# Layer-0 expert routing of a two-layer kernel: transposed one-hot matrices compared on VectorE, first expert results taken earlier, search differences made ahead

## Chip, cores, metric

One core of one Trainium2 chip. The time is the device time in microseconds of one launch, median of the runs; beside it stands one profiled execution of the same program.

## What is computed

x is (2, 512, 128), 1024 tokens. Two layers follow each other, each an attention against 77 context rows and an expert feed-forward. The parts that the change touches are the feed-forward of layer 0 and the start of layer 1:

```python
# layer 0, experts choose their tokens: N = 1024, E = 8, k = N / E = 128
route_prob = softmax(xf @ Ws + bs, axis=-1).T
route_vals, routes = top_k(route_prob, k)               # for each expert its 128 best tokens
xin = xf[routes]
h = gelu(einsum('ekd,edf->ekf', xin, W1) + b1)          # F = 512
out = (einsum('ekf,efd->ekd', h, W2) + b2) * route_vals[..., None]
final = zeros((N, D)).at[routes.reshape(-1)].add(out.reshape(-1, D))
# x = x + final; then layer 1: one-head attention on LN(x), 32 experts of width 64 and a shared one
```

## The kernel before

Tokens lie as 8 tiles of 128 rows (`xs`). Five engines run their own instruction streams and meet at semaphores; the order in each stream is written out by hand, and on each engine it is the order of execution. SyncE issues most of the DMAs (SPq), GpSimd the indirect ones (POOLq). On VectorE `link(...)` issues an instruction and waits for its end.

After the layer-0 attention (until 75 us) the router's softmax gives `pr`, 8 tiles by 8 experts. What follows, by stages:

- **Search** (L1592 to L1625). The 128th largest probability of each expert is found digit by digit in base 8: 10 rounds, five on the upper 16 bits and five on the lower. In each VectorE makes 7 candidates (`cand`, L1601), compares all values with them (`cmp`, L1604), TensorE sums over partitions with a matrix of ones (L1098), VectorE keeps the candidates that at least 128 values reach (L1622) and takes the largest (L1625). While the counts are made, VectorE does odd pieces: parts of `gate_lo` and `up_lo`, the low parts of the layer-1 gate and up weights (whole minus high part, L1585, 272 columns a piece, 16 pieces in all, 6 of them here and 10 among the expert results). TensorE runs three filler products of 512 columns (`keep_clock`, L897), which compute nothing.
- **Ranks and slots** (L1111 to L1121, L1632 to L1636). Products with triangular matrices and matrices of ones give each chosen token its slot among the 128 of its expert. Nine fillers follow.
- **One-hot matrices** (L1641). For each of 8 experts and 8 tiles VectorE compares slot numbers with the token's slot: `S`. TensorE multiplies them with the token's probability (in three bf16 parts) and number: five columns (L1137, `slots_rows`). VectorE adds the two columns of the number (`idx`, L1649). GpSimd then gathers the 128 normalised rows of the expert from DRAM (L608, `fetch`). The probabilities of all experts are summed once at the end (L1658).
- **Experts**. TensorE turns the gathered rows (L1155), ScalarE copies them (L775), products with W1 (L1165), gelu on ScalarE, products with W2 (L1175). VectorE adds the bias (L1664) and weighs with the probability (L1668, L1672).
- **Back to the tokens**. Results of experts 0 to 4 are added into two tables in DRAM with indirect adds (`add_rows`, L620), even ones into `x_rows`, which holds x, odd ones into `s_rows`, which starts at zero. All 8 gathers stand ahead of the 5 adds in GpSimd's queue, and an add waits for the one before it on the same table. Experts 5 to 7 go back by TensorE: their one-hot matrices are turned there (L1147, three times 8 products, copied by ScalarE, L790) and multiplied with three bf16 parts of the weighed result (L1184, `scatter`, 12 short products each for two halves of the tokens). SyncE reads both tables back once their adds have landed. VectorE adds the scattered part to the rows of `s_rows` (L1682) and this to the rows of `x_rows` (L1684); the sum is x2.
- **Layer-1 scores**: turn of x2 (L1224), raw scores (L1230), softmax, turn of the probabilities (L1237), attend (L1243), each for two halves of the tokens. Then the router and the dense loop over 34 chunks of experts until the end.

Of the kernel before, what the change touches and what calls it, by code (L numbers as in the profile page):

```python
# [5 lines left out]
ALU = mybir.AluOpType  # L6
ACT = mybir.ActivationFunctionType
X = mybir.AxisListType.X
# [6 lines left out]
P = 128  # L15
# [18 lines left out]
FIRST_LO, ABOVE = 1, 40000  # L34
# [12 lines left out]
CUT = 8  # L47
DE = 5

KEEP = {"rows": 3, "fetch": 7, "x2": 2, "raw": 0, "turn": 3, "start": 8, "context": 2, "softmax": 8, "search": 3, "ranks": 9, "probs": 2, "norm3": 14, "zhi": 3}  # L50
# [4 lines left out]
def block_kernel(nc, x, ctx, ctx_t, cols, f_pair, f_head, row, w_kv, wq_t, w_out, w1, w2, b2, l1w, gate, up, down,  # L55
                 out):
    es = ExitStack()
    with es:
# [36 lines left out]
        digit_i = sb("digit_i", [P, NM], I32)  # L95
        digits = sb("digits", [P, HALF, NM], U16)
# [53 lines left out]
        s_rows = nc.dram_tensor("s_rows", (N, P), F32).ap()  # L150
        zero = sb("zero", [P, P])
        xb = sb("xb", [P, T, P])
        cand = sb("cand", [P, 2, NM, E0], U16)
        best = sb("best", [P, 3, NM + 1, E0], U16)
# [72 lines left out]
        up_hi = sb("up_hi", [P, CHS * P], F32R)  # L227
        z_hi = sb("z_hi", [P, N], F32R)
# [60 lines left out]
        ones_ready = sem("ones_ready")  # L289
# [63 lines left out]
        st_done = sem("st_done")  # L353
        idx_done = sem("idx_done")
        idx_ready = sem("idx_ready")
        ids_ready = sem("ids_ready")
# [5 lines left out]
        y2_ready = sem("y2_ready")  # L362
        zero_ready = sem("zero_ready")
# [12 lines left out]
        gate_split = sem("gate_split")  # L376
        mhi_ready = sem("mhi_ready")
# [42 lines left out]
        def _(sp):  # L420
# [22 lines left out]
            sp.wait_ge(zero_ready, 1)  # L443
# [27 lines left out]
        def _(pool):  # L471
# [8 lines left out]
            g.memset(ones16[:], 1.0).then_inc(ones_ready, 1)  # L480
# [9 lines left out]
            link(g.memset(neghalf[:], -0.5))  # L490
            g.memset(minus_mean[:], -1.0 / P)
# [16 lines left out]
            def first_rstd(a, b):  # L508
# [14 lines left out]
            g.iota(digit_i[:], [[1, NM]], base=1, channel_multiplier=0)  # L523
# [5 lines left out]
             .then_inc(ids_ready, 1)  # L529
            g.memset(zero[:], 0.0).then_inc(zero_ready, 1)  # L530
# [4 lines left out]
            for k in range(HALF):  # L535
                ins = g.tensor_scalar(digits[:, k, :], digit_i[:], float(1 << 3 * (HALF - 1 - k)), None, ALU.mult)
            link(ins)
            g.tensor_scalar(cand[:, 1], digits[:, 0, :].unsqueeze(2).broadcast_to([P, NM, E0]), float(FIRST_LO), None,
                            ALU.add)
            g.memset(best[:, 2], float(FIRST_LO))  # L540
            g.memset(best[:, 0:2], 0.0).then_inc(moe_consts_ready, 1)
# [69 lines left out]
            def add_rows(e):  # L611

                pool.wait_ge(y2_ready, e + 1)
# [32 lines left out]
        def _(act):  # L646
# [5 lines left out]
            act.wait_ge(consts_ready, 1)  # L652
# [110 lines left out]
            load_table(ACT.Gelu_apprx_tanh)  # L763
            for whole, hi, name in ((gs, gate_hi, "gate"), (us, up_hi, "up")):
# [3 lines left out]
            for t in range(T):  # L768
                a.activation(z[:, t, :], xs[:, t, :], ACT.Identity, bias=nmr[:, t:t + 1], scale=rstd[:, t:t + 1])\
                 .then_inc(zn_ready, 1)  # L770
# [16 lines left out]
            def st_copy(e):  # L787

                act.wait_ge(st_done, e - DE + 1)
                a.activation(ST[:, e - DE].rearrange("p t s -> p (t s)"), bank16(3), ACT.Copy).then_inc(ST_ready, 1)  # L790

            rows_turned(0)
            rows_turned(1)
            for e in range(E0):
                gelus(e)
                if 3 <= e < 3 + E0 - DE:
                    st_copy(e - 3 + DE)
                if e + 2 < E0:
                    rows_turned(e + 2)
# [41 lines left out]
            zcopy(1, 2)  # L841
            exps_1(0)
            probs_copy(0)
            z_pair(0)
# [45 lines left out]
        def _(pe):  # L890
# [8 lines left out]
            pe.wait_ge(ones_ready, 1)  # L899
            keep_clock(KEEP["start"], 6)  # L900

            pe.wait_ge(consts_ready, 1)
# [191 lines left out]

            for k in range(SEARCH):
# [9 lines left out]
                else:  # L1105
                    keep_clock(KEEP["search"], 6)

# [16 lines left out]
            keep_clock(KEEP["ranks"], 3)  # L1124

            pe.wait_ge(prp_ready, 1)
            pe.wait_ge(ids_ready, 1)
            pe.wait_ge(ident16_ready, 1)

            def slots_rows(e):  # L1130

                if e >= 2:
                    pe.wait_ge(idx_ready, e - 1)
# [7 lines left out]
            def st_turn(e):  # L1141

                pe.wait_ge(pv_sum, 2)
                if e > DE:
                    pe.wait_ge(ST_ready, e - DE)
                for t in range(T):
                    ins = tr(bank16(3)[:, P * t:P * t + P], S[:, t, e, :], ident16[:])  # L1147
                ins.then_inc(st_done, 1)

            def turn_rows(e):  # L1150

                pe.wait_ge(xg_in[e % 4], 16 * (e // 4 + 1))
                if e >= 2:
                    pe.wait_ge(xin_ready, e - 1)
# [24 lines left out]
            def scatter(b, e):  # L1179

                pe.wait_ge(yp_ready, e - DE + 1)
                for t in range(TB):
                    for part in range(3):
# [6 lines left out]
            keep_clock(KEEP["rows"], 6)  # L1190
            slots_rows(1)
            keep_clock(KEEP["rows"], 6)
# [7 lines left out]
            for e in range(E0):  # L1200
# [9 lines left out]
                if 2 <= e < 2 + E0 - DE:  # L1210
                    st_turn(e - 2 + DE)
                if e == DE + 1:
                    pe.wait_ge(ST_ready, E0 - DE)
                    scatter(0, DE)
# [723 lines left out]
```

## Time and profile before

| | us |
|---|---|
| median of 3 runs | 234.74 (234.47 to 235.84) |
| the profiled execution, its own time | 236.17 |
| its span, first to last instruction | 233.7 |
| TensorE busy | 210.4 (90%) |
| VectorE busy | 177.3 (76%) |
| ScalarE busy | 115.4 (49%) |
| GpSimd busy | 115.8 (50%) |

The span is 2.5 us shorter than the execution's own time, which includes what lies around the program. Busy time counts an engine's instructions, not its waits; fillers count as busy on TensorE. The mean granted TensorE clock of the span was 0.991 of full speed. All times below are microseconds from the first instruction of the profiled execution.

### The profile page before, as it was taken

What the parts mean: (1) busy time and instruction counts of PE and PEld (TensorE: products, weight loads), DVE (VectorE), ACT (ScalarE), POOL (GpSimd) and SP (SyncE); (2) the same over time, 40 slices, a digit from 0 to 9 for tenths busy, and PEclk for the clock granted to TensorE, in tenths of its full rate; (3) what the DMA queues carried; (4) which work ended last, traced back from release to release, by engine and by line L of the source; (5) the groups of instructions that cost most, each with busy time, mean ns of one, the idle gap of its engine ahead of it and who ended that gap; (6) DMA issues with size and microseconds to landing.
All of it is one profiled execution on the core that took longest, in us unless ns stands there. A gap on an engine that the chain in (4) does not pass through costs nothing.

```text
span 233.7 us, 4177 instructions
## 1 busy us (share of the span) xinstructions
PE 210.4 (90%) x1425; PEld 158.5 (68%) x1425; DVE 177.3 (76%) x551; ACT 115.4 (49%) x230; POOL 115.8 (50%) x135
## 2 busy tenths in 40 slices
PE   7789999999989656889997897889999999999984
PEld 2576688888889322459996655758777777777752
DVE  2699798899862888897865865997999855766674
ACT  2079485465434950006891216569555555444450
POOL 5377759958983000274770241201067767767700
PEclk9999999999999999999999799999999999999999
DMA  4907672000003991011237000000000000001001
GB/s 115 343 25 173 254 289 95 1 4 0 0 0 65 429 359 52 0 36 45 31 29 191 3 0 0 3 1 1 0 0 3 1 0 0 0 12 36 0 0 45
DMA packets 11560, 15.43 MB, mean 66 GB/s; under 512 B 885, under 2 KB 10261, under 8 KB 10901
## 3 DMA queue, kind: packets, MB, share of 16 engines
q1 hardware_dynamic: 10417, 13.81, 18.0%
q0 software_dynamic: 976, 0.85, 2.4%
q10 hardware_dynamic: 148, 0.52, 0.6%
q8 instruction: 11, 0.18, 0.3%
q14 instruction: 8, 0.07, 0.1%
HBM read 12.74 MB, written 2.42 MB: 65 GB/s over the span
## 4 chain that ended last, share of the span: by engine, by line
PE 55%; DVE 24%; DMA 7%; POOL 5%; issue 4%; ACT 3%; DVEq 0%; POOLq 0%; ACTq 0%
PE ps L1294 6%; PE ps L1296 6%; PE ps L1295 6%; PE ps L1349 3%; DMA xs<-in_x_dram 3%; PE ps L1334 3%; PE ps L1346 3%; PE ps L1347 3%; PE ps L1050 3%; PE ps L1165 3%; PE ps L1013 2%; DVE region L1641 2%; DMA x_rows<-region,idx 2%; DVE sm L1511 2%; DVE cmp L1604 2%
## 5 line engine op out<-in xcount | busy, mean ns | idle before, releaser
L641 POOL TENSOR_TENSOR hw_lo<-hw,hw_hi 128x512 fp32r<-128x512 f32 x28 | 35.5, 1293 | 21.8 <-ACT hw_hi L865 21.8
L884 ACT ACTIVATE sg<-ps 128x512 f32<-128x512 f32 x34 | 20.1, 595 | 31.0 <-PE ps L1296 26.4
L1845 DVE TENSOR_TENSOR hw<-region,ps 128x512 f32<-128x512 f32 x32 | 21.1, 686 | 14.7 <-PE ps L1334 13.1
L897 PE MATMUL ps<-ones 128*128 128x512 bf16 x91 | 25.1, 405 | 1.0 <-POOL ones L480 1.0
L1832 DVE TENSOR_TENSOR region<-sg,ps 128x512 f32<-128x512 f32 x34 | 23.1, 681 | 3.0 <-PE ps L1296 2.7
L865 ACT ACTIVATE hw_hi<-hw 128x512 fp32r<-128x512 f32 x32 | 18.9, 623 | 1.9 <-DVE hw L1845 1.8
L1050 PE MATMUL ps<-U,region 128*128 128x128 f32 x160 | 19.2, 275 | 0.2 <-ACT region L725 0.2
L574 POOL TENSOR_TENSOR region<-region,rc 128x1024 f32<-128x1024 f32 x8 | 15.3, 1917 | 8.1 <-DVE rc L1512 8.1
L1050 PEld LDWEIGHTS ps<-U,region 128*128 128x128 f32 x160 | 18.6, 192 | 0.4 <-issue 0.4
L1346 PE MATMUL ps<-hw_hi,dn_lo 128*128 128x512 f32 x34 | 17.2, 506 | 0.0
L725 ACT ACTIVATE region<-ps 128x512 f32<-128x512 f32 x16 | 8.7, 595 | 14.8 <-PE ps L1037 14.8
L503 POOL TENSOR_SCALAR veps<-mv 128x4 f32<-128x4 f32 (+3 forms) x8 | 1.9, 232 | 27.3 <-DVE mv L1409 23.4
L1294 PE MATMUL ps<-z_hi,gate_hi 128*128 128x512 f32 x33 | 13.9, 422 | 0.5 <-DVE xs L1712 0.5
L1349 PE MATMUL ps<-hw_lo,dn_hi 128*128 128x512 f32 x34 | 13.6, 401 | 0.8 <-DVE hw_lo L1850 0.6
L1294 PE MATMUL ps<-z_hi,up_hi 128*128 128x512 f32 x33 | 13.0, 394 | 1.1 <-DVE region L1832 1.1
L897 PEld LDWEIGHTS ps<-ones 128*128 128x128 bf16 x91 | 8.2, 102 | 7.9 <-issue 1.7
L1347 PE MATMUL ps<-hw_hi,dn_hi 128*128 128x512 f32 x34 | 13.4, 395 | 0.0
L775 ACT ACTIVATE wv<-ps 128x128 f32<-128x128 f32 x8 | 2.2, 278 | 22.5 <-PE ps L1155 22.4
L1500 DVE TENSOR_REDUCE mx<-ps 128x12 f32<-128x924 f32 (+1 forms) x16 | 12.5, 780 | 1.1 <-PE ps L1017 1.1
L1511 DVE TENSOR_REDUCE sm<-region 128x16 f32<-128x1232 f32 x8 | 11.4, 1431 | 2.4 <-ACT region L716 2.0
L1504 DVE TENSOR_TENSOR region<-ps,mx 128x924 f32<-128x924 f32 (+1 forms) x16 | 12.8, 800 | 0.5
L1296 PE MATMUL ps<-z_hi,gate_lo 128*128 128x512 f32 x33 | 12.9, 391 | 0.0
(313 smaller groups left out, 551.0 us busy)
## 6 DMA issues: line engine op xcount, KB each, us to landing
w1s<-in_w_dram SPq DMA_DIRECT2D x1, 2048.0 KB, 7.7
w2s<-in_w_dram SPq DMA_DIRECT2D x1, 2048.0 KB, 12.9
dn<-in_down_dram SPq DMA_DIRECT2D x1, 1088.0 KB, 8.8
gs<-in_gate_dram SPq DMA_DIRECT2D x1, 1088.0 KB, 5.0
us<-in_up_dram SPq DMA_DIRECT2D x1, 1088.0 KB, 7.4
wk<-in_w_kv_dram SPq DMA_DIRECT2D x1, 512.0 KB, 4.6
wqT<-in_wq_t_dram SPq DMA_DIRECT2D x1, 512.0 KB, 8.0
xs<-in_x_dram ACTq DMA_DIRECT2D x1, 512.0 KB, 7.3
```

The costliest lines, as they stand in the source:

```text
L641: g.tensor_tensor(hw_lo[:, n % 3, :], hidden(n), hw_hi[:, n % 3, :].bitcast(F32), ALU.subtract)\
L865: a.activation(hw_hi[:, n % 3, :], hidden(n), ACT.Copy).then_inc(hwhi_ready, 1)
L884: a.activation(sg[:, n % 2, :], bank(gate_bank(n)), ACT.Silu).then_inc(sg_ready, 1)
L897: mm(bank(b), ones16[:], ones16[:].unsqueeze(1).broadcast_to([P, 4, P]), start=True, stop=True)
L1050: ins = mm(bank(6 + s, 0, P), pT[:, s, c, :], U[:, b, c, :], start=(c == 0), stop=(c == NC - 1))
L1294: mm(to, hi[:, w], z_hi[:, r], start=True, stop=False)
L1296: return mm(to, lo[:, w], z_hi[:, r], start=False, stop=True)
L1346: mm(bank(6), dn_lo[:, w], hw_hi[:, k, :], start=(c == 0), stop=False)
L1347: mm(bank(6), dn_hi[:, w], hw_hi[:, k, :], start=False, stop=False)
L1349: mm(bank(6), dn_hi[:, w], hw_lo[:, k, :], start=False, stop=(c == CH)).then_inc(dn_done, 1)
L1832: v.tensor_tensor(hu[:, n % NHU, :], sg[:, n % 2, :], bank(up_bank(n)), ALU.mult).then_inc(hu_ready, 1)
L1845: v.tensor_tensor(hw[:, m % NHW, :], hu[:, n % NHU, :], bank(4 + m % 2), ALU.mult).then_inc(hw_ready, 1)
```

## The change

Eight edits go together.

1. The candidates are no longer made in each round. While TensorE counts, VectorE makes the differences between the values and the multiples of the coming digit (`pre`, 448 values of 16 bits), and the next compare sets these against what has been found. Digits found are summed, not taken as a maximum; the values are raised by a base so that no difference falls below zero.
2. The low parts of the gate and up weights are made by TensorE (identity times whole minus high part, 12 parts of up to 384 columns) and copied by ScalarE (`low_part`, `low_copy`): 8 in rounds 2 to 9 in place of fillers, 4 after the ranks in place of the nine. ScalarE also takes three small additions and copies (`k1T`, `c1`, `M1`), and makes the rows for DRAM between these copies.
3. The probabilities are summed expert by expert, behind each row number.
4. The 64 rows of slot numbers are turned once by TensorE (`turn_slots`), copied by ScalarE, stored to DRAM (16 KB), and those of experts 5 to 7 are read back to all 128 partitions (`sr`, 768 KB). ScalarE issues both transfers and waits for the first. VectorE compares them with a column of slot numbers: one instruction of 1024 values for each of the three experts. The turns and copies of one-hot matrices are gone.
5. Bias times probability is made ahead (`bias_rows`); weighing is then one instruction (`weigh_rows`). The first two are placed among the one-hot matrices of the last expert.
6. GpSimd's order is six gathers, add 0, gather 6, add 1, gather 7, adds 2 to 4.
7. The rows read back are added to each other first, the scattered part last. A scatter follows the parts of its result one by one, and of the second half of the tokens two scatters stand in the score stage.
8. In the score stage the second half's turn and raw scores stand later, and fillers are distributed anew.

```diff
             for k in range(SEARCH):
-                cur, nxt, cnd = best[:, 2 if k == HALF else k % 2], best[:, (k + 1) % 2], cand[:, int(k == HALF)]
+                cur, nxt = found(k), best[:, (k + 1) % 2]
...
-                else:
-                    link(v.tensor_tensor(cnd, cur[:, 0, :].unsqueeze(1).broadcast_to([P, NM, E0]),
-                                         digits[:, k % HALF, :].unsqueeze(2).broadcast_to([P, NM, E0]), ALU.add))
...
+                else:
+                    v.tensor_tensor(cmp[:], pre[:, k % 2], cur[:, 0, :].unsqueeze(1).unsqueeze(1).broadcast_to([P, NM, T, E0]),
+                                    ALU.is_ge).then_inc(cmp_ready, 1)
...
+                elif k < SEARCH - 1:
+                    link(v.tensor_tensor(pre[:, (k + 1) % 2], half[:].unsqueeze(1).broadcast_to([P, NM, T, E0]),
+                                         digits[:, (k + 1) % HALF].unsqueeze(2).broadcast_to([P, NM, T, E0]), ALU.subtract))
                 dve.wait_ge(cnt_done, k + 1)
...
+            def low_part(n):
+
+                j, c0, c1_ = LOW[n]
+                whole, hi = ((gs, gate_hi), (us, up_hi))[j]
+                to, r = bank(n % 2, 0, P * (c1_ - c0)), slice(P * c0, P * c1_)
+                pe.wait_ge(split_hi, j + 1)
+                if n >= 2:
+                    pe.wait_ge(gate_split, n - 1)
+                mm(to, neg_r[:], hi[:, r], start=True, stop=False)
+                mm(to, ident[:], whole[:, r], start=False, stop=True).then_inc(low_done, 1)
...
-            keep_clock(KEEP["ranks"], 3)
+            low_part(8)
+            low_part(9)
+            low_part(10)
+            low_part(11)
...
+            act.wait_ge(sr_done, 1)
+            a.activation(sr16[:], bank(1, 0, P, T * E0), ACT.Copy).then_inc(sr_ready, 1)
+            act.wait_ge(sr_ready, 1)
+            act.dma_start(sr_dram.rearrange("o (r k) -> (o r) k", k=P), sr16[:]).then_inc(sr_stored, 16)
+            act.wait_ge(sr_stored, 16)
+            late = sr_dram.rearrange("o (t e k) -> o t e k", t=T, e=E0)[:, :, DE:E0, :]
+            act.dma_start(sr[:], late.broadcast_to([P, T, LATE, P])).then_inc(sr_in, 16)
             rows_turned(0)
             rows_turned(1)
...
-            for e in range(E0):
+            for e in range(6):
                 fetch(e)
-            for e in range(DE):
+            add_rows(0)
+            fetch(6)
+            add_rows(1)
+            fetch(7)
+            for e in range(2, DE):
                 add_rows(e)
...
+                v.tensor_reduce(pv[:, e:e + 1], bank(2 + e % 2, at, 3), X, ALU.add).then_inc(pv_sum, 1)
...
+            bias_rows(0)
+            one_hot(7, 0, 3)
+            row_numbers(6)
+            weigh_rows(0)
+            one_hot(7, 3, T)
+            bias_rows(1)
+            weigh_rows(1)
+            row_numbers(7)
+            bias_rows(2)
+            bias_rows(3)
+            def turned_one_hot(e):
+
+                dve.wait_ge(sr_in, 16)
+                v.tensor_scalar(ST[:, e - DE], sr[:, :, e - DE, :], slot_col[:], None, ALU.is_equal).then_inc(ST_ready, 1)
+
+            for e in range(2, E0):
+                weigh_rows(e)
+                if e + 2 < E0:
+                    bias_rows(e + 2)
+                if 2 <= e < 2 + LATE:
+                    turned_one_hot(e - 2 + DE)
...
             turn_x2(0)
-            keep_clock(KEEP["x2"], 6)
+            scatter(1, DE + 1)
             raw_scores(0)
-            turn_x2(1)
-            keep_clock(KEEP["probs"], 6)
-            raw_scores(1)
+            scatter(1, DE + 2)
             keep_clock(KEEP["raw"], 6)
             turn_probs(0)
+            turn_x2(1)
             keep_clock(KEEP["turn"], 6)
             attend_1(0)
+            raw_scores(1)
             keep_clock(KEEP["norm3"], 6)
```

The fillers of "raw", "turn" and "norm3" go from 0, 3 and 14 to 4, 1 and 8.

## Rows read from the trace of the kernel before

**Rows 1.** Timeline of GpSimd (POOL), 20 to 22 us: start us, us, what, [idle before].

```profile
21.43 2.81 POOL L546 TENSOR_TENSOR M_lo<-M,M_hi 128x1232 fp32r<-128x1232 f32 x1 [0.84 <-ACT M_hi L686]
```

**Rows 2.** Timeline of VectorE (DVE), search, row numbers, first weighing.

```profile
87.27 0.43 DVE L1585 TENSOR_TENSOR gate_lo<-gs,gate_hi 128x272 fp32r<-128x272 f32 x1
87.83 0.22 DVE L1622 SCALAR_TENSOR_TENSOR best<-ps,cand 128x56 uint16<-128x56 f32 x1
...
88.38 0.22 DVE L1601 TENSOR_TENSOR cand<-best,digits 128x56 uint16<-128x56 uint16 x1
88.63 0.39 DVE L1604 TENSOR_TENSOR cmp<-code,cand 128x448 bf16<-128x448 uint16 x1
...
103.64 0.22 DVE L1649 TENSOR_SCALAR idx<-ps 128x1 int32<-128x1 f32 x1 [0.25 <-PE ps L1137]
...
110.68 0.24 DVE L1658 TENSOR_REDUCE pv<-ps 128x4 f32<-128x12 f32 x2
110.95 0.29 DVE L1664 TENSOR_TENSOR region<-ps,b2s 128x128 f32<-128x128 f32 x1
```

**Rows 3.** Chain of waits, 95 to 145 us: start us, us, what.

```profile
97.17 1.88 DVE region L1641 x11
...
108.07 0.25 PE ps L1137 x4
...
112.52 0.45 PE ps L1147 x8
...
120.74 4.48 DMA x_rows<-region,idx
...
125.23 2.75 DMA xs<-x_rows
...
128.08 0.70 DVE xs L1684
...
130.23 1.67 PE ps L1230 x8
```

**Rows 4.** Timeline of TensorE (PE): a count, fillers, expert products, first turn of x2.

```profile
89.07 0.38 PE L1098 MATMUL ps<-cmp,ones 128*128 128x56 bf16 x8 [0.63 <-DVE cmp L1604]
...
95.95 2.10 PE L897 MATMUL ps<-ones 128*128 128x512 bf16 x9
...
103.88 1.13 PE L1165 MATMUL ps<-wv,w1s 128*128 128x128 f32 x8 [0.27 <-ACT wv L775]
...
128.91 0.63 PE L1224 MATMUL ps<-ident,xs 128*128 128x128 f32 x4 [2.01 <-DVE xs L1684]
```

**Rows 5.** Timeline of ScalarE (ACT): the first copy of gathered rows.

```profile
103.45 0.28 ACT L775 ACTIVATE wv<-ps 128x128 f32<-128x128 f32 x1 [18.42 <-PE ps L1155]
```

**Rows 6.** DMA issues: out<-in, queue, count, KB each, median us to landing.

```profile
z_rows<-z SPq DMA_DIRECT2D x1, 512.0 KB, 4.4
...
wqT<-z_rows,idx POOLq DMA_INDIRECT x8, 2.5
...
cl<-in_cols_dram SPq DMA_DIRECT2D x1, 19.0 KB, 1.8
```

**Rows 7.** Timeline of GpSimd: gathers and indirect adds.

```profile
107.46 0.94 POOL L608 DMA_INDIRECT wqT<-z_rows,idx  x1 [0.69 <-DVE idx L1649]
...
111.04 0.94 POOL L608 DMA_INDIRECT wqT<-z_rows,idx  x1 [1.19 <-DVE idx L1649]
112.28 1.63 POOL L620 DMA_INDIRECT x_rows<-region,idx  x1 [0.31 <-issue]
...
116.45 1.55 POOL L620 DMA_INDIRECT x_rows<-region,idx  x1 [0.65 <-issue]
...
120.74 1.64 POOL L620 DMA_INDIRECT x_rows<-region,idx  x1 [0.65 <-issue]
```

**Rows 8.** Windows: stretch, us, then each engine's busy us, PEclk, DMA share, GB/s.

```profile
131.00:132.00 1.00, 1.00 (x7) 1.00 (x7) 0.45 (x2) 0.00 (x0) 0.56 (x1) 0.50 0.00 0
...
134.00:135.00 1.00, 1.00 (x11) 1.00 (x11) 0.97 (x9) 0.36 (x1) 0.00 (x0) 0.99 0.00 0
```

More of the change, by code:

```diff
@@ L33 @@
 SEARCH, HALF = 10, 5
-FIRST_LO, ABOVE = 1, 40000
+BASE, FIRST_LO, ABOVE = 7 << 12, 1, 40000
 NM = 7
@@ L46 @@
 CATCH_UP = 14
-CUT = 8
+LOW = [(0, 3 * c, min(3 * c + 3, 17)) for c in range(6)] + [(1, 3 * c, min(3 * c + 3, 17)) for c in range(6)]
+LOW_AT = 2
 DE = 5
-KEEP = {"rows": 3, "fetch": 7, "x2": 2, "raw": 0, "turn": 3, "start": 8, "context": 2, "softmax": 8, "search": 3, "ranks": 9, "probs": 2, "norm3": 14, "zhi": 3}
+KEEP = {"rows": 3, "fetch": 7, "x2": 2, "raw": 4, "turn": 1, "start": 8, "context": 2, "softmax": 8, "search": 3, "ranks": 9, "probs": 2, "norm3": 8, "zhi": 3}
 NHU, NHW = LEAD + 3, 3
@@ L227, in block_kernel @@
         up_hi = sb("up_hi", [P, CHS * P], F32R)
+        with ExitStack() as before:
+            sr = before.enter_context(nc.sbuf_tensor("sr", [P, T, LATE, P], BF16))
         z_hi = sb("z_hi", [P, N], F32R)
@@ L288, in block_kernel @@
         ctx_rstd = sem("ctx_rstd")
-        ones_ready = sem("ones_ready")
         x_stats = sem("x_stats")
@@ L763, in _ @@
             load_table(ACT.Gelu_apprx_tanh)
+            act.wait_ge(l1k_done, 1)
+            a.activation(k1T[:], bank(3, 0, BJ), ACT.Identity, bias=cl[:, 5:6]).then_inc(l1k_ready, 1)
             for whole, hi, name in ((gs, gate_hi, "gate"), (us, up_hi, "up")):
@@ L1139, in slots_rows, with turn_slots @@
                 ins.then_inc(idx_done, 1)
[L1141 to L1148, printed above, removed]
+            def turn_slots():
+                pe.wait_ge(gate_split, len(LOW))
+                tr(bank(1, 0, P, T * E0), slot[:].rearrange("p t e -> p (t e)"), ident[:]).then_inc(sr_done, 1)
             def turn_rows(e):
                 pe.wait_ge(xg_in[e % 4], 16 * (e // 4 + 1))
+                if e == 0:
+                    pe.wait_ge(gate_split, 11)
                 if e >= 2:
@@ L1179, in scatter @@
             def scatter(b, e):
-                pe.wait_ge(yp_ready, e - DE + 1)
-                for t in range(TB):
-                    for part in range(3):
+                for part in range(3):
+                    pe.wait_ge(yp_ready, 3 * (e - DE) + part + 1)
+                    for t in range(TB):
                         ins = mm(bank(3 + b, P * t, P), ST[:, e - DE, TB * b + t, :], yp[:, e - DE, part, :],
@@ L1189, in _ @@
             slots_rows(0)
-            keep_clock(KEEP["rows"], 6)
+            keep_clock(2, 6)
             slots_rows(1)
-            keep_clock(KEEP["rows"], 6)
+            turn_slots()
             slots_rows(2)
@@ L1209, in _ @@
                     slots_rows(6 + e)
-                if 2 <= e < 2 + E0 - DE:
-                    st_turn(e - 2 + DE)
                 if e == DE + 1:
+                    pe.wait_ge(pv_sum, E0)
                     pe.wait_ge(ST_ready, E0 - DE)
                     scatter(0, DE)
-            scatter(0, DE + 1)
+            for e in range(DE + 1, E0):
+                scatter(0, e)
             scatter(1, DE)
-            scatter(1, DE + 1)
-            scatter(0, DE + 2)
-            scatter(1, DE + 2)
             def turn_x2(b):
```

201 lines of the change are left out of this document (107 added, 94 removed).

## The prediction, made before the changed kernel ran

> **What bounds the kernel now.** I read the page's head first, then the chain of waits between 95 and 145 us, then each engine's timeline there. The profiled span is 233.7 us. Until 78 us nothing changes but GpSimd's tables: five products and one more table of 56 values instead of 7, and a column of slot numbers. They lie ahead of an instruction that waited 0.84 us for ScalarE [rows 1]. I cost them at nothing. Uncovered they would be some 0.8 us on GpSimd alone, ahead of a product that the third tile of scores needs only some 5 us later. After 146 us the dense loop follows whatever comes before it at a fixed distance, so the change is decided between 78 and 137 us.
>
> Four stretches stand in the chain. First the search: ten rounds in which VectorE compares, TensorE counts, VectorE decides [rows 2]. Then the one-hot matrices on VectorE, 11 in 1.88 us, 0.171 each; the PE count for the seventh expert still waits for them at 108.07 [rows 3]. Then expert products with the turning of one-hot matrices between them (0.45 us a turn) [rows 3]. From 118 us on TensorE isn't the bound: the last indirect add starts on GpSimd at 120.74, lands 4.48 us later, the rows are read back in 2.75, and VectorE's add at 128.08 releases the turn of x2 [rows 3]. Turn, raw scores (1.67 at 130.23), softmax and attend follow, through which the chain runs nearly without slack [rows 3].
>
> **The change, part by part.** Times are on the clock of the profiled run, minus meaning earlier.
>
> Search. `cand` (L1601) is gone from nine of ten rounds (not from round 5, which hasn't one): from its start at 88.38 to the compare at 88.63 is 0.25 us, all on the chain: 9 x 0.25 = **-2.25** [rows 2]. The subtraction made ahead (448 values of 16 bits, the compare's shape, 0.39) takes the place of the low-weight piece (0.43, begun 87.27), after which the engine was free at 87.70 and the count arrived at 87.83 [rows 2]. So it is hidden. Were it at one value a cycle like the fp32 piece (272 values in 0.43), about 0.6, it would cost 0.1 a round; were there no overlap, 0.39 a round, more than the gain. I take hidden, by the compare's row.
>
> Low weights. They move from VectorE to TensorE and ScalarE: per part one fp32r and one fp32 product of 384 columns. Eight records of 128 fp32 columns (two a product) end 0.95 us apart in flow, 0.119 each (busy 1.13 with the last one's drain) [rows 4], so 384 fp32 columns cost 2 x 0.33; nine fillers of 512 columns take 2.10 [rows 4], 0.23 each, so 384 fp32r columns cost 0.17. A part is 0.84 against 0.70 for the three fillers it replaces. Before a count TensorE idled 0.63 [rows 4]; less 0.25 and 0.14 it still idles 0.24. Nothing. But four parts stand after the ranks in place of nine fillers: 3 x 0.84 + 0.58 = 3.1 against 2.1. The fillers began at 95.95, so parts end at 95.95 - 2.25 + 3.1 = 96.8, while the first one-hots are ready at 97.17 - 2.25 + 8 x 0.171 = 96.3. The first row numbers come at about 97.3, and VectorE reaches them at 96.8: **+0.5** (bounds 0 and 1.0). ScalarE's copies fit: it sat idle 18.42 us before 103.45 [rows 5].
>
> Row numbers. Each now has a reduction behind it, 0.12 to 0.13 us (two in 0.24) [rows 2]. Six precede the seventh expert's matrices: 0.78. VectorE waited for such numbers anyway, 0.25 us at 103.64 [rows 2] and less at the next, which absorbs some: **+0.5** (bounds 0.3 and 0.8). Expert products after 108.07 are thus 2.25 - 0.5 - 0.5 = **1.25 earlier**.
>
> Slot rows. One transposition, then a 16 KB store by ScalarE, on which ScalarE waits, then a broadcast of 768 KB in 768-byte pieces. Behind these waits stands the copy of the first gathered rows (103.45, now about 102.1). The transposition should end near 98.9; ScalarE's copy takes 0.3; a 19 KB transfer lands in 1.8 [rows 6]; with 0.4 to issue the second it is free at 101.5. Slack 0.6: nothing, and up to 0.7 if the store took 3 us. The broadcast: 512 KB in 512-byte rows took 4.4 [rows 6], so 768 KB about 6, landing at 107.5; its reader comes at 112. Three turns leave TensorE, 3 x 0.45 = 1.35 [rows 3]: real, but off the path, as the products already end early enough. The VectorE compare that replaces them (1024 values) lies between 0.3 and eight single ones, 1.4, where the low weights' 0.79 were.
>
> The Trainium skill (DMA: Bandwidth & Descriptors, "Anatomy of one DMA") says 2.0 us plus bytes over 436 GB/s; the broadcast would then land in an estimated 3.8 us. No run here shows this shape.
>
> Early y and the adds. The first weighing of rows comes after the seventh expert's matrices: 108.07 - 1.25 = 106.8, then bias 0.32 and weighing 0.32 (0.29 for 128 values, 110.95) [rows 2], three one-hots 0.51, row number and reduction 0.26: 108.2, GpSimd at 108.5, where the first add stood at 112.28 [rows 7]. That is 3.8 earlier, but GpSimd's queue is in order, and two gathers now lie among the adds. An add 1.63, a gather 0.94, and 0.3 before each [rows 7]: two pairs are 6.3, so add 2 starts at 114.85 against 116.45: 1.6 earlier only. Same-table adds are 4.29 apart (116.45 to 120.74) [rows 7]: add 4 at 119.1, landed 123.6, read back 126.4. Gather 7 lands 2.5 after 113.6 [rows 6], at 116.1, about when TensorE wants it. **x2** was ready at 128.78. Now two adds of 0.7 follow the read-back instead of one (the scattered part was added before it): 126.4 + 0.1 + 1.4 = 127.9. Net **-0.9** (bounds -2.2 and +0.3). TensorE's scatters end near 122.9, not late.
>
> Score stage. TensorE idles from 122.9 to 128, 5 us in place of 2.01 [rows 4]. Before, the clock was granted at 0.50 (the lower level, 1.2 GHz) between 131 and 132 and back at 0.99 in 134 to 135 [rows 8], 5 us after work resumed. Raw scores took 1.67 in it [rows 3]. Now a scatter of 12 short products stands between turn and raw scores (0.7, or 1.3 at the lower clock), later than the copy it overlaps (0.6): raw scores start about 0.7 to 0.8 later. Taking the second batch's raw scores from between gives 0.3 back, so attend comes **+0.4** later relative to x2 (-0.2 if the clock stays full, +1.8 if it stays low to the end).
>
> Sum: -2.25 + 0.5 + 0.5 gives -1.25; queue and extra add turn it to -0.9; +0.4 leaves **-0.5**: 235.7 for a profiled execution, whose own 236.17 lies 1.43 over the median. From the median 234.74: **234.2 us**.
>
> **The rivals.**
> - *Search gain carried through*, 232.5: x2 and clock costs are absent and 2.2 of the search saving arrives. For it: the adds start 3.8 us earlier, and had add 2 to wait only for its table it could start at 112.8. Against it: GpSimd's in-order queue. 0.22.
> - *Low clock to the end of the score stage*: +1.8 in place of +0.4, 235.6. For it: idle time more than doubled. Against: dense work follows. 0.13.
> - *Slower: the broadcast stands ahead of the gathers.* It starts at 101.7, gather 3 is issued near 102.6 and wanted near 107.9. If gathers waited for it, everything slips by its landing past 107.9; a 768 KB transfer of 8.5 us gives +2.3 from there, 236.5; at 6 us it costs nothing. Against: rows of 512 bytes at 4.4 us. 0.12.
> - *Subtraction not hidden* (the change doesn't do what it says): 0.39 x 8 against 2.25, 236.0. 0.04.
> - *GpSimd held off by VectorE's long compares*: up to 1.4 on add 2, 235.6. Against: a gather took 0.94 beside running one-hots (107.46) as without them (111.04) [rows 7]. 0.05. The Trainium skill (GPSIMD Engine Reference, "Key points") says that the two share their SBUF interfaces and contend in two-port modes; by this rule this rival would hold, and the trace speaks against it.
> - The forecast: 0.44.
>
> **How the numbers follow.** The forecast's own range is 233.2 to 235.2. Carried-through lies below it, the slower cases above: 232.3 to 236.3 leaves about 2 in 10 out. A measurement here tells about 1% (2.3 us) from no change. Faster by more needs the first rival and some luck in its terms: 0.18. Slower by more is the broadcast's upper part or two mishaps together: 0.09. Within: 0.73.
>
> **What would show it.** Search rounds 0.25 shorter, compare following the reduction; a wait of about 0.5 before the first row number; the first add near 108.5, add 2 near 114.9 with GpSimd busy before it; last add near 119; x2 about 0.9 earlier; the lower clock through the turn of x2 and the scatters. I am wrong if add 2 starts by 113, if gathers land later than 2.5 us, or if ScalarE reaches its first row copy after TensorE's turn.

## The result, and the profile after

| | us | ratio to the kernel before |
|---|---|---|
| before, on the same chip | 234.87 (4 runs) | |
| after | 238.88 (4 runs, 237.04 to 239.56) | 1.0163, 95% interval 1.0122 to 1.0204 |
| after, the profiled execution | 238.27, span 236.5 | |

The kernel became slower by 1.6%, where 0.2% faster had been forecast and 236.3 us was the end of the range. The span grew by 2.8 us. In all tables "us" is the median of all runs of a kernel, while the ratios leave out the few runs in a slower state of the chip, so the two need not agree to the last tenth. Follow the new trace in the prediction's order.

The search, on VectorE's timeline of after (columns as in [rows 2]): one round, the one long round, and the first row number.

```profile
78.93 0.39 DVE L1645 TENSOR_TENSOR cmp<-pre,best 128x448 bf16<-128x448 uint16 x1
79.24 0.39 DVE L1654 TENSOR_TENSOR pre<-high,digits 128x448 uint16<-128x448 uint16 x1
79.87 0.22 DVE L1657 TENSOR_SCALAR best<-ps 128x56 uint16<-128x56 f32 x1 [0.24 <-PE ps L1147]
80.12 0.27 DVE L1661 TENSOR_REDUCE best<-best 128x8 uint16<-128x64 uint16 x1
80.42 0.39 DVE L1645 TENSOR_TENSOR cmp<-pre,best 128x448 bf16<-128x448 uint16 x1
...
81.91 0.39 DVE L1645 TENSOR_TENSOR cmp<-pre,best 128x448 bf16<-128x448 uint16 x1
...
83.20 0.22 DVE L1657 TENSOR_SCALAR best<-ps 128x56 uint16<-128x56 f32 x1 [0.60 <-PE ps L1147]
...
83.75 0.39 DVE L1645 TENSOR_TENSOR cmp<-pre,best 128x448 bf16<-128x448 uint16 x1
...
97.74 0.22 DVE L1685 TENSOR_SCALAR idx<-ps 128x1 int32<-128x1 f32 x1 [0.46 <-PE ps L1190]
```

A round takes 80.42 - 78.93 = 1.49 us, before 1.66: 0.17 saved, not 0.25. The subtraction lies within the wait for the count. One round takes 1.84 (81.91 to 83.75). The one-hot matrices begin at 95.40, before at 97.17 [rows 3]; 0.5 of these 1.77 us is an earlier start of the search in this execution. The stall before the first row number is 0.46, as forecast. So far only the search has brought less than forecast. Then ScalarE, GpSimd and TensorE, each on its timeline:

```profile
99.63 0.51 ACTq L827 DMA_DIRECT2D sr_dram<-sr  x1
101.40 0.40 ACTq L830 DMA_DIRECT2D sr<-sr_dram  x1
102.37 0.28 ACT L812 ACTIVATE wv<-ps 128x128 f32<-128x128 f32 x1 [2.77 <-PE ps L1206]
```

```profile
101.27 0.94 POOL L618 DMA_INDIRECT wqT<-z_rows,idx  x1 [0.48 <-DVE idx L1685]
103.05 0.95 POOL L618 DMA_INDIRECT wqT<-z_rows,idx  x1 [0.84 <-DVE idx L1685]
104.75 0.95 POOL L618 DMA_INDIRECT wqT<-z_rows,idx  x1 [0.74 <-DVE idx L1685]
108.25 0.95 POOL L618 DMA_INDIRECT wqT<-z_rows,idx  x1 [2.55 <-DVE idx L1685]
110.41 1.63 POOL L630 DMA_INDIRECT x_rows<-region,idx  x1 [1.21 <-DVE region L1698]
...
116.84 1.57 POOL L630 DMA_INDIRECT x_rows<-region,idx  x1 [0.30 <-issue]
...
122.55 1.55 POOL L630 DMA_INDIRECT x_rows<-region,idx  x1 [2.27 <-DMA x_rows<-region,idx]
```

```profile
107.20 0.33 PE L1206 MATMUL ps<-ident,wqT 128*128 128x128 f32 x1 [1.65 <-DMA wqT<-z_rows,idx]
...
109.04 2.05 PE L1216 MATMUL ps<-wv,w1s 128*128 128x128 f32 x8
```

The broadcast is issued at 101.40, in the middle of the issue of gather 2 (101.27). The view of the gathers' line, restricted to that one and then to gather 3, gives their landing times; all eight took 2.5 to 3.0 us in the trace of before. The third view is that of the broadcast.

```profile
L618 POOL DMA_INDIRECT wqT<-z_rows,idx x1: 944/944/944, 101.3 to 101.3; - x1
...
DMA to landing us min/median/max: 5.9/5.9/5.9
```

```profile
L618 POOL DMA_INDIRECT wqT<-z_rows,idx x1: 947/947/947, 103.1 to 103.1; - x1
...
DMA to landing us min/median/max: 5.6/5.6/5.6
```

```profile
L830 ACTq DMA_DIRECT2D sr<-sr_dram x1: 397/397/397, 101.4 to 101.4; - x1
...
DMA to landing us min/median/max: 5.6/5.6/5.6
```

Gather 2 lands at 107.2, and TensorE, which has nothing else in its order, stops for it: the turn at 107.20 waited 1.65 us "<-DMA wqT<-z_rows,idx". Before, the same turn ran at 106.48 without a wait. Row number 5 stands behind it in TensorE's queue, so GpSimd waits 2.55 us before gather 5, where it waited 0.69 before [rows 7]. The first add starts at 110.41: 1.9 earlier than before (112.28), but 1.9 later than forecast (108.5). The windows of after (columns as in [rows 8]) show two more things:

```profile
105.00:106.00 1.00, 0.56 (x5) 0.36 (x4) 0.84 (x6) 0.38 (x2) 0.69 (x1) 1.00 1.05 267
106.00:107.00 1.00, 0.00 (x0) 0.00 (x0) 0.00 (x0) 0.00 (x0) 0.00 (x0) 1.00 0.65 204
...
109.00:110.00 1.00, 1.00 (x8) 1.00 (x9) 0.96 (x7) 0.00 (x0) 0.19 (x1) 0.50 0.10 29
...
133.00:134.00 1.00, 1.00 (x6) 1.00 (x6) 0.00 (x0) 0.00 (x0) 0.58 (x1) 0.50 0.07 16
134.00:135.00 1.00, 1.00 (x9) 1.00 (x9) 0.22 (x2) 0.00 (x0) 0.00 (x0) 0.50 0.00 0
```

Between 105 and 106 the DMA engines are full (share 1.05); in the next microsecond not one compute engine works. Two microseconds after TensorE resumes, its granted clock is 0.50 for three microseconds, and the expert product at 109.04 takes 2.05 instead of 1.14. It is 0.50 again through the score stage, still at 134 to 135, where before it was back at 0.99 [rows 8].

The chain of waits of after, from the second add to x on (it answers to the lower part of [rows 3]):

```profile
116.84 4.98 DMA x_rows<-region,idx
...
122.55 3.59 DMA x_rows<-region,idx
...
126.15 2.75 DMA xs<-x_rows
...
129.03 0.70 DVE xs L1744
...
129.75 0.70 DVE xs L1749
...
130.59 1.09 PE ps L1272 x4
131.68 1.28 PE ps L1235 x12
132.96 1.74 PE ps L1278 x8
```

x2 is ready at 130.45, before at 128.78: +1.67. Attend's result is used at 139.87, which is 9.42 after x2, where it was 137.21, 8.43 after: +0.99. These two are 2.66 of the 2.8 us. The second add to x landed in 4.98 us, and the last one had to wait for it.

### The profile page after: what moved, and what is told of

Its sections match the earlier page's. It is cut to its first block, busy times and chain, and to the rows that moved or that the text cites. A ratio compares the mean times of both kernels' runs of the same rounds, so it can differ in the third digit from the quotient of the medians.

```text
span 236.5 us, 4145 instructions
## 1 busy us (share of the span) xinstructions
PE 213.6 (90%) x1393; PEld 163.8 (69%) x1393; DVE 173.7 (73%) x540; ACT 118.7 (50%) x244; POOL 117.0 (49%) x137
## 4 chain that ended last, share of the span: by engine, by line
PE 54%; DVE 21%; issue 7%; DMA 7%; POOL 7%; ACT 3%; SPq 1%; DVEq 0%; POOLq 0%; ACTq 0%
PE ps L1342 6%; PE ps L1344 5%; PE ps L1343 5%; DMA x_rows<-region,idx 4%; PE ps L1397 3%; PE ps L1382 3%; PE ps L1394 3%; PE ps L1395 3%; PE ps L1087 3%; POOL wqT L618 2%; PE ps L1050 2%; DMA wk<-in_w_kv_dram 2%; DVE sm L1559 2%; PE ps L1147 2%; POOL region L584 2%
## 5 line engine op out<-in xcount | busy, mean ns | idle before, releaser
L934 PE MATMUL ps<-ones 128*128 128x512 bf16 x46 | 13.9, 438 | 1.0 <-POOL ones L489 1.0
L1343 PE MATMUL ps<-z_lo,gate_hi 128*128 128x512 f32 x33 | 12.9, 391 | 0.0
L1344 PE MATMUL ps<-z_hi,up_lo 128*128 128x512 f32 x33 | 12.9, 390 | 0.0
```

What stands on the lines that cost most here:

```text
L1343: mm(to, hi[:, w], z_lo[:, r], start=False, stop=False)
L1344: return mm(to, lo[:, w], z_hi[:, r], start=False, stop=True)
```

## The experiments

Theory 1: the broadcast's bytes stand among the gathers, and TensorE waits. Theory 2: the longer idle time before x2 keeps the clock low through the score stage. Theory 3: the thinned fillers between row-number products (the change has two and none, before three and three) cost. Each ratio is to the kernel before on the same chip, with its 95% interval; kernels of one paragraph ran on one chip.

**Part 4 taken out, and part 4 alone; TensorE filled ahead of x2.** a_turns is the changed kernel with TensorE's turns and ScalarE's copies again in place of the slot rows:

```diff
-                v.tensor_scalar(ST[:, e - DE], sr[:, :, e - DE, :], slot_col[:], None, ALU.is_equal).then_inc(ST_ready, 1)
...
+                for t in range(T):
+                    ins = tr(bank16(3)[:, P * t:P * t + P], S[:, t, e, :], ident16[:])
```

> The changed kernel with the transposed one-hot matrices made on TensorE again: three times 8 turns and three ScalarE copies instead of the slot rows' turn, store and broadcast. Theory 1, the broadcast holds up the gathers that are in flight with it: in the changed kernel gathers 2, 3 and 4 landed 5.9, 5.6 and 4.1 us after issue; here all land in 2.5 to 3.0, TensorE no longer waits 1.65 us before it turns the rows of expert 2, its clock stays at 1.0 between 108 and 113 us, the first indirect add starts near 108.5 and x2 is ready near 128.3. Time 235.0 to 236.3. Rival A, the order of adds and gathers on GpSimd and the score stage make the loss: the gathers land sooner, but the time stays at 238 or more, since adds end as late as before.

b_bcast is the kernel before with the opposite exchange.

> The kernel before with the broadcast part alone: slot rows turned, stored and broadcast by ScalarE, compared on VectorE behind the weighing of experts 2 to 4, no turns of one-hot matrices on TensorE. Three semaphores are merged into one to make room, which moves nothing. Theory 1: gather 2 is issued within 0.5 us of the broadcast and lands after 5 to 6 us instead of 2.5, TensorE waits 1 to 2 us for it, and the time is 236.5 to 238.5. Rival B, the broadcast is harmless and saves TensorE 1.35 us of turns: 233.5 to 235.

a_fill is the changed kernel, with TensorE kept busy while it waits for x2:

```diff
...
+            scatter(1, DE + 1)
+            scatter(1, DE + 2)
+            keep_clock(8, 6)
...
             turn_x2(0)
-            scatter(1, DE + 1)
+            keep_clock(KEEP["x2"], 6)
             raw_scores(0)
-            scatter(1, DE + 2)
```

> The changed kernel with TensorE kept busy while it waits for x2: the two scatters of the second half of the tokens stand ahead of the turn of x2 again, followed by 8 fillers, and 2 fillers stand between turn and raw scores. Theory 2, idle time of 3.85 us and the scatters between turn and scores cost the score stage about 1 us through the lower clock: clock 1.0 from 129 to 137 us, from x2 ready to the end of attend 7.2 to 7.5 us instead of 9.3, time 236.5 to 237.8. Rival: the clock falls all the same or the stage is bound by VectorE, no change, 238.9.

a_turns_fill has both (six fillers).

> Both edits together, with 6 fillers. If the two theories are right and their costs add, 233.3 to 235; if either is wrong, 236 or more.

| kernel | us | ratio |
|---|---|---|
| a_turns | 236.89 | 1.0083 (1.0051 to 1.0116) |
| b_bcast | 238.21 | 1.0111 (1.0068 to 1.0154) |
| a_fill | 237.43 | 1.0126 (1.0052 to 1.0200) |
| a_turns_fill | 237.33 | 1.0098 (1.0068 to 1.0128) |

Part 4 alone costs 1.1% (its gathers 2 to 4 landed in 5.4, 5.7 and 4.2 us), and without it half of the loss is gone, though a_turns stayed above its expected 235.0 to 236.3. Filling did not help beyond what the intervals can tell. Where it went is in a_fill's windows:

```profile
130.00:132.00 2.00, 1.74 (x14) 1.24 (x13) 1.42 (x8) 0.60 (x1) 0.94 (x2) 1.00 0.00 0
132.00:134.00 2.00, 0.99 (x6) 0.26 (x3) 1.15 (x5) 0.00 (x0) 0.69 (x1) 1.00 0.00 0
134.00:136.00 2.00, 0.70 (x3) 0.70 (x4) 1.93 (x7) 0.46 (x1) 0.00 (x0) 0.77 0.00 0
136.00:138.00 2.00, 2.00 (x11) 1.81 (x10) 1.18 (x8) 1.19 (x2) 1.15 (x2) 0.50 0.00 0
```

The clock stays full to 134 now, but TensorE is busy for only 1.69 of the four microseconds from 132 to 136, and the clock is down by 136 instead: the low stretch was moved, not removed (x2 to attended 9.6 us). a_fill also shows what of the late x2 is not the broadcast: its gather 2 took 6.0 us, but its second add to x landed in 3.5 us instead of 4.98, and x2 was ready at 129.57 instead of 130.45. So some 0.9 of the 1.67 us in the profile of after goes with that one slow landing, whose cause no run shows.

a_turns was still 0.8% slow. Its windows show the clock down while the seven fillers ahead of the first gathered rows ran, and on TensorE's timeline these took 3.07 us (1.67 in l2_nolink below, at full clock, and also in after itself):

```profile
101.00:102.00 1.00, 1.00 (x3) 0.30 (x2) 1.00 (x10) 0.00 (x0) 0.52 (x2) 0.50 0.26 66
102.00:103.00 1.00, 1.00 (x4) 0.41 (x3) 0.60 (x4) 0.00 (x0) 0.45 (x1) 0.50 0.01 0
```

```profile
100.80 3.07 PE L930 MATMUL ps<-ones 128*128 128x512 bf16 x7
```

**The parts one after another, without the broadcast.** All have three and three fillers. l1_search is the kernel before with parts 1 and 2; l2_early_y adds parts 3, 5 and 6, and of part 7 the scatter that follows the parts of its result; a_turns_rows is a_turns with the fillers; a_turns_rows_add also adds the scattered part before the rows of x are back.

```diff
             slots_rows(0)
-            keep_clock(2, 6)
+            keep_clock(KEEP["rows"], 6)
             slots_rows(1)
...
+            keep_clock(KEEP["rows"], 6)
```

> The kernel before with edits 1 and 2 alone (differences made ahead, low weights on TensorE and ScalarE); one-hot matrices turned on TensorE, adds, weighing, scatters, score stage and all fillers but the nine after the ranks as before. Theory: rounds of 1.49 us as in the changed kernel instead of 1.66, the first one-hot matrix 1.3 to 1.8 us earlier, the first row number 0.5 us late behind the four low parts, everything after it earlier by about 1.0, x2 ready near 127.8. Time 233.7 to 234.6. Rival: TensorE's thinner work lets its clock fall between 98 and 104 us and gives the gain back: 235 to 236.

> The same with edits 3, 5 and 6 as well (probabilities summed expert by expert, bias ahead, two weighings among the last one-hot matrices, gathers 6 and 7 among the adds). Theory: the first add starts 1.5 to 3 us earlier than with edits 1 and 2 alone, but the third one waits for GpSimd behind two gathers, 6.4 us after the first, so the last add gains 0.5 to 1.5 us over l1_search: 233 to 234.2. Rival: the in-order queue gives nothing, time as l1_search or above it.

> a_turns with three fillers after each of the first two row-number products, as before the change, in place of two and none. In a_turns seven fillers after the third product took 3.07 us at the lower clock (granted 0.50 at 101 to 103 us) where they took 1.67 in the changed kernel. Theory 3, the thinned fillers let the clock fall there in some runs: here it stays at 1.0 from 98 to 106 us, the seven take 1.67, time 234.6 to 236.0 against 236.9. Rival: the fall comes from elsewhere, the fillers still run at 0.50 in the profile, and the time stays at 236.5 to 237.

> The same with the first half's scattered part added to the rows of the second table before the x rows are read back, so that one add of 0.7 us instead of two stands between read-back and x2. Theory: x2 ready 0.7 us earlier relative to the landing of the read-back, time 0.5 to 0.8 below a_turns_rows. Rival: the score stage waits for something else, no difference.

| kernel | us | ratio | first add, second and third to x, x2 ready (profile) |
|---|---|---|---|
| l1_search | 235.59 | 1.0003 (0.9962 to 1.0044) | 111.60, 115.76, 119.73, 128.4 |
| l2_early_y | 234.94 | 1.0000 (0.9959 to 1.0042) | 108.84, 115.26, 119.27, 127.75 |
| a_turns_rows | 235.42 | 1.0002 (0.9965 to 1.0038) | 108.94, 115.36, 119.58, 128.02 |
| a_turns_rows_add | 234.99 | 0.9994 (0.9965 to 1.0023) | 109.41, 115.83, 119.90, 127.69 |

The whole change without its broadcast and with the old fillers is level with before; a_turns, with the thin fillers, was at 1.0083 on another chip, and the intervals do not meet. l1_search, l2_early_y and a_turns_rows_add did not reach the times expected of them; the last has one add instead of two between read-back and x2 (126.99 to 127.69), but its time can't be told from that of a_turns_rows. In l2_early_y the first add comes 2.8 us earlier than in l1_search, the second only 0.5: the two gathers in GpSimd's queue put 6.42 us between them. The search gain too is cut, by the landings: l1_search started its last add 1.0 us earlier than [rows 3] shows for the kernel before, and read the rows back in 3.67 us instead of 2.75.

**The broadcast elsewhere, and two better versions.** a_rows is the changed kernel with three and three fillers. a_rows_late is the same with the broadcast issued later and read one weighing later:

```diff
-            act.dma_start(sr[:], late.broadcast_to([P, T, LATE, P])).then_inc(sr_in, 16)   # ahead of rows_turned(0)
...
             for e in range(E0):
                 gelus(e)
                 if e + 2 < E0:
                     rows_turned(e + 2)
+                if e == 1:
...
+                    act.dma_start(sr[:], late.broadcast_to([P, T, LATE, P])).then_inc(sr_in, 16)
```

> The changed kernel with three fillers behind each of the first two row-number products, as the kernel before has them; the broadcast stays. If the thinned fillers and the broadcast each cost their own 0.8% (as the versions without the broadcast showed: 1.0083 with the thinned fillers, 1.0002 with all of them), this gives 1.008, and its gathers 2 to 4 still land in 4 to 6 us. If the broadcast hurt only because TensorE's clock fell with it, this gives 1.000 to 1.003.

> The same fillers, and the same broadcast of 768 KB issued only behind the gelus of the second expert (near 108 us, when gathers 0 to 5 have landed) and read one weighing later, near 115 us. Theory 1 (the broadcast costs by standing among the gathers that TensorE waits for): gathers 0 to 5 land in 2.5 to 3 us again, ratio 0.999 to 1.003, x2 ready within 0.5 us of 128. Rival (768 KB and three wide VectorE compares cost wherever they stand, for instance because the first scattered add or gather 6 now lands late): 1.006 to 1.010, and it shows as a gather 6 of 4 us or more, or an add to x that lands over 4.8 us after its start.

l2_nolink is l2_early_y with the subtraction no longer waited for by itself, l2_gather7 the same with the last gather behind the third add (operands shortened in the first edit):

```diff
-                    link(v.tensor_tensor(pre[...], half..., digits..., ALU.subtract))
+                    steps[0] += 1
+                    v.tensor_tensor(pre[...], half..., digits..., ALU.subtract).then_inc(dve_step, 1)
...
             add_rows(1)
-            fetch(7)
-            for e in range(2, DE):
+            add_rows(2)
+            fetch(7)
+            for e in range(3, DE):
```

> The version with the search, early y and gathers among the adds (no broadcast, all fillers), and without VectorE's own wait for the end of the subtraction made ahead: the wait of the decision covers it. Theory: that wait puts 0.06 to 0.08 on each round, so a round falls from 1.49 to 1.41 to 1.43 us, the one the prediction gave it; with 8 rounds 0.5 us, ratio 0.997 to 0.999. Rival: the decision is held by TensorE's counts alone, the round stays at 1.49 and the ratio at 1.000.

> The same, with the last gather behind the third add instead of ahead of it. Theory (the two gathers in GpSimd's queue are what keeps the second add to x at 6.4 us behind the first): the second add to x starts near 114.0 instead of 115.3, the last one near 118.6 instead of 119.3, x2 ready 0.6 earlier, ratio 0.995 to 0.998; the last gather's rows arrive near 118.5 and TensorE's scatters still end ahead of x2. Rival: TensorE's last expert, held by the late gather, becomes the bound of x2, ratio 1.000 or over.

| kernel | us | ratio |
|---|---|---|
| a_rows | 238.59 | 1.0130 (1.0054 to 1.0206) |
| a_rows_late | 236.04 | 1.0042 (1.0006 to 1.0079) |
| l2_nolink | 233.96 | 0.9933 (0.9897 to 0.9968) |
| l2_gather7 | 233.09 | 0.9923 (0.9885 to 0.9961) |

In a_rows the old fillers did not bring the ratio down to the 1.008 expected, so the costs of broadcast and thin fillers do not simply add. The same 768 KB seven microseconds later cost far less: 1.0042, just above the range that theory 1 expected. It left at 108.62, all gathers issued up to then had landed in 2.4 to 3.2 us, and x2 was ready at 127.67. But gather 6 took 4.0, and the first add to x, issued 0.09 us behind the broadcast, landed in 5.7 us instead of 3.4: both are signs that the expectation gave for its rival. The second add to x started only at 115.19 and did not have to wait for it. So where the bytes stand is most of their price. Here they delayed two of three transfers issued beside them (the add to s_rows at 111.94 took its usual 3.4), and something of the price may remain.

In l2_nolink a round is 1.41 us, 0.08 shorter, as VectorE's timeline shows: the decision starts 0.86 behind the compare instead of 0.94.

```profile
79.05 0.39 DVE L1654 TENSOR_TENSOR cmp<-pre,best 128x448 bf16<-128x448 uint16 x1
79.36 0.38 DVE L1664 TENSOR_TENSOR pre<-high,digits 128x448 uint16<-128x448 uint16 x1
79.91 0.22 DVE L1668 TENSOR_SCALAR best<-ps 128x56 uint16<-128x56 f32 x1 [0.17 <-PE ps L1143]
80.16 0.27 DVE L1672 TENSOR_REDUCE best<-best 128x8 uint16<-128x64 uint16 x1
80.46 0.39 DVE L1654 TENSOR_TENSOR cmp<-pre,best 128x448 bf16<-128x448 uint16 x1
```

Both versions beat both kernels, by more than was expected of them. The wait cost more than 0.08 a round: the long round of 1.84 us, which l1_search and l2_early_y have too, is 1.42 here, and from the first compare to the last the search takes 13.58 us instead of 14.49. That is 0.9 us of l2_nolink's 1.6 (234.94 and 1.0000 were measured for l2_early_y on another chip); the rest is not explained. In l2_gather7 the second add to x starts at 113.27, two microseconds earlier than in l2_early_y, and what is late next stands in its chain: the gather, and TensorE behind it. x2 is ready at 127.0, against 126.6 in l2_nolink, so the 0.6 us expected of the new order did not come, and the gain over l2_nolink is inside the intervals.

These two and l2_early_y have the same score stage, to the letter. From x2 to attended it took 7.98 us in l2_early_y and l2_gather7 at full clock, and 9.78 in l2_nolink, where the clock was 0.50 from 128 to 134. One execution thus says little about an order in the score stage: the 0.99 us of after lies within what the same code shows from one profile to the next, and theory 2 stays open.

```profile
113.27 1.39 POOL x_rows L626
...
115.15 2.95 DMA wqT<-z_rows,idx
...
118.15 0.33 PE ps L1211
...
122.78 2.69 PE ps L1240 x48
...
126.32 0.70 DVE xs L1752
```

**Traffic alone, and thin fillers alone.** t_traffic is l2_nolink plus a store and a broadcast of constants at the old place, which nobody reads; TensorE and VectorE do what they did (the edit is shortened). b_thin is the kernel before, l2_thin is l2_nolink, each with two and no fillers.

```diff
...
+            act.wait_ge(idx_ready, 2)
+            act.dma_start(sr_dram..., ident16[0:T * E0, :]).then_inc(sr_stored, 16)
+            act.wait_ge(sr_stored, 16)
+            act.dma_start(sr[:], late.broadcast_to([P, T, LATE, P])).then_inc(sr_in, 16)
             rows_turned(0)
```

> The version of 0.9933 with nothing changed in what TensorE and VectorE do, and only the traffic of part four added: a store of 16 KB by ScalarE and the broadcast of 768 KB, issued beside the third gather as in the changed kernel, from constants, and read by nobody. Theory 1 (the traffic among the gathers is the cost): gathers 2 to 4 land in 4 to 6 us and the ratio rises by 0.008 to 0.013, to 1.001 to 1.007. Rival (the cost of part four lies in what else it changes, VectorE's wide compares and TensorE's empty places): it stays at 0.992 to 0.996.

> The kernel before with only the fillers between its first row-number products thinned, from three and three to two and none, as the change has them. Theory 3 (the thinned fillers let TensorE's clock fall before the first gathered rows arrive, so that the seven fillers there take up to 3 us instead of 1.67): ratio 1.005 to 1.010, with a granted clock of 0.50 somewhere between 100 and 106 us in the profile. Rival (the difference between the two versions without the broadcast, 1.0083 and 1.0002, came from different chips): 0.998 to 1.003 and a full clock.

> The same thinning in the version with the new search, early y and gathers among the adds, without the broadcast and without the subtraction's own wait, which measured 0.9933 with all fillers. Theory 3: 1.000 to 1.003. Rival: 0.992 to 0.995.

| kernel | us | ratio |
|---|---|---|
| t_traffic | 237.37 | 1.0058 (1.0022 to 1.0094) |
| b_thin | 236.59 | 1.0058 (1.0026 to 1.0090) |
| l2_thin | 233.60 | 0.9903 (0.9869 to 0.9937) |

From 0.9933 (l2_nolink, on another chip) to 1.0058 by bytes that nobody reads: 1.25%, 2.9 us, with intervals that lie far apart; l2_thin, on the same chip as t_traffic, stood at 0.9903. ScalarE's own wait for the store is not the cause: it copies the first gathered rows 0.31 us behind TensorE's turn in both (101.76 after 101.45, in l2_nolink 101.66 after 101.35). That settles theory 1. The lines of t_traffic, from the view of gather 2 and from TensorE's timeline, repeat those of after:

```profile
L617 POOL DMA_INDIRECT wqT<-z_rows,idx x1: 942/942/942, 100.7 to 100.7; - x1
...
DMA to landing us min/median/max: 6.1/6.1/6.1
```

```profile
106.80 0.33 PE L1219 MATMUL ps<-ident,wqT 128*128 128x128 f32 x1 [1.86 <-DMA wqT<-z_rows,idx]
```

The first add starts at 110.00, in l2_nolink at 107.82; the last one at 120.52 and 118.67; x2 is ready at 128.64 and 126.61.

Theory 3 is half settled. In the kernel before, thin fillers cost 0.6%: the clock is 0.50 at 103 to 105 and the seven fillers take 2.31 us. In l2_thin they cost nothing, and the clock in its profile is full throughout. The other profiles agree that it happens in some executions: of the six kernels with thin fillers four show the seven at a lower clock (a_turns 3.07 us, a_fill 2.85, a_turns_fill 2.46, b_thin 2.31) and two do not (after and l2_thin, 1.67); of the eleven with the old fillers none does. With the broadcast in, 1.0163 and 1.0130 can't be told apart. So this term is real, but its share in the changed kernel's 1.6% stays open.

## Why the prediction was wrong

- **Search**: -2.25 was forecast, 0.25 a round. 0.17 came. The subtraction was hidden as argued, but its own wait (`link`) put 0.08 on most rounds and 0.42 on one; without it nearly the whole saving was there (-2.16 in l2_nolink). About -1.3 arrived net of the earlier start.
- **Four parts after the ranks**: forecast as a stall of 0.5 before the first row number; 0.46 measured. **Reductions**: costed at 0.12 to 0.13 each. Their records are 0.15 long but overlap their neighbours: the next one-hot matrices start 0.21 behind the row number (97.74 to 97.95) instead of 0.13 (98.97 to 99.10), so each cost 0.08 there.
- **The broadcast: the step that failed.** The prediction put it as "landing at 107.5; its reader comes at 112", hence nothing, and weighed the collision in a rival through gather 3 ("issued near 102.6 and wanted near 107.9 ... at 6 us it costs nothing"). The landing was right: 5.6 us, 107.0. The Trainium skill (DMA: Bandwidth & Descriptors, "Anatomy of one DMA") gives its fit for DMAs on the GpSimd path, and ScalarE issued this one; the 3.8 us estimated from it was too short, and the measured 5.6 decides. What it would delay was wrong. The gather that mattered was gather 2, issued 0.13 us ahead of the broadcast and wanted at 105.6; it took 5.9 us instead of 2.5, and gather 3 took 5.6. The price was taken from the broadcast's own reader and from one neighbour; it had to be taken from each of the three transfers that overlapped it and its reader. Bytes alone measured 2.9 us. The rival of the slower side, at 0.12, came near the mechanism, but with the wrong gather: it priced a landing at 6 us at nothing. One of the prediction's own signs of being wrong, gathers that land later than 2.5 us, showed.
- The Trainium skill (DMA: Bandwidth & Descriptors, "Issuing engines are not separate DMA queues") says that DMAs from the scalar, sync or gpsimd engine end up on the same 16 DMA engines and interleave. The trace agrees: ScalarE's broadcast doubled the landing of GpSimd's gathers while the share stood at 1.0. From 103 to 107 us its queue took 76% of the 16 engines' time and that of the gathers 14%.
- **GpSimd's queue** between the adds: 6.3 us forecast, 6.43 measured in after (110.41 to 116.84), 6.42 in l2_early_y. The first add, forecast at 108.5, came at 108.84 once the broadcast was gone. Right. In after the second add also landed late (4.98 us) and held the last one until 122.55, against 119.1. GpSimd was not held off by VectorE's long compares, the last rival: gather 7 at 115.54, beside one of them (115.58), took 0.99 us, as it did in l2_early_y, which has none.
- **x2**: -0.9 forecast, +1.67 measured; a_turns_rows, the same without the broadcast and with the old fillers, gave 128.02, which is -0.76. With the thin fillers, a_turns still gave 129.24, which is +0.46. So two terms stood at nothing without being nothing, the broadcast and the fillers. That the rest comes to -0.76 is in part luck: the search brought 1.0 less than forecast, and cheaper reductions and a last landing of 4.10 us instead of 4.48 made up for most of it.
- **Score stage**: +0.4 forecast, +0.99 measured in after, where the clock stayed at 0.50 until 136. In a_turns_rows it was +0.2. As the same code gave 7.98 and 9.78 us in two profiles, neither figure tests the +0.4. The rival of the low clock was forecast on its own; in the run it came on top of the late x2, so cases taken as alternatives added up. The remedy of theory 2, filling ahead of x2, did not pay.
- **Fillers** between the row-number products: not costed at all. 0.6% in the kernel before, none in l2_thin; unsettled in the changed kernel.

## What to carry to other kernels

A transfer is not free because its own reader comes late: list every transfer that is in flight beside it, with the moment when each is wanted, the one issued just before it included. If the chain waits for small gathers, put bulk traffic where none is in flight; the same 768 KB cost 1.25% (2.9 us) among the gathers and, seven microseconds later, 0.4% (a_rows_late against a_turns_rows, with intervals that overlap). A wait by which an engine confirms its own hidden work still costs on each turn of a loop, and is worth folding into the next wait.

## What the runs showed of the hardware

- A broadcast of 768 KB in 768-byte pieces took 5.4 to 5.8 us in six kernels. Gathers of 64 KB beside it took 4.0 to 6.1 us, also one that had been issued 0.13 us before it; in the kernels without it gathers took 2.4 to 3.7, most of them 2.5. One issued 0.75 us before its end took 2.8 (a_fill). Of two indirect adds beside it one took 5.7 us, the other 3.4 as usual (a_rows_late).
- TensorE's granted clock was still 1.00 while the engine stood still at 106 to 107 in after and fell to 0.50 at 109, when it was busy again. The product there took 0.91 more than its 1.14. The same followed a wait of 1.41 us in a_rows, but not waits of 1.86 in t_traffic and 1.20 in b_bcast: the price of a wait can be paid twice, and was in two of these four profiles.
- The time to read 256 KB back varied from 2.67 to 3.74 us, and the landing of an indirect add into x, with no broadcast in flight, from 3.2 to 5.0, so that an add one microsecond earlier did not always bring an earlier x2.
